# Head pairs of the second attention written out four at a time, softmax denominators inverted one stage earlier, and routing by smaller groups at the end

## The chip, the cores and the metric

The kernel runs on one core of a Trainium2 chip. The core has TensorE (PE, matmuls), VectorE (DVE), ScalarE (ACT), GpSimd (POOL) and SyncE (SP, which issues the plain DMA transfers). Each engine runs its own list of instructions in order; they wait for each other through semaphores. The metric is the device time of one execution in microseconds (us), the median of several runs.

## The reference

Two transformer layers with adaptive layer norm on x of shape 4 x 1024 x 128 (4 batches, 1024 tokens). Cut to what the change touches:

```
h = layernorm(x) * (1 + ca) + sa
# first attention: 16 heads of 8 columns, no softmax
scores = sum over 5 freqs of alpha * sin(2*pi*sim/freq + phi);  w = sigmoid(scores)
w = w / (sum(w) + 1e-10);  out = w @ v @ Wo + bo;  layernorm;  x = x + ga * out
# first experts: top 1 of 16, at most 256 tokens each, in order of the tokens
idx = argmax(softmax(h @ Wg + bg));  pos = running count of idx;  keep = pos < 256
buf[idx, pos] = h;  y = relu(buf @ W1 + b1) @ W2 + b2;  x = x + gb * y[idx, pos] * gate
# second attention: 16 heads of 64 columns, causal
weights = softmax(mask(q @ k.T / 8));  x = x + ga * (weights @ v) @ wo.T
# second experts: top 2 of 8, dense
```

## The kernel before

The program is a row of stages, each a block in which all five engines work and at whose end they meet: a first stage (norms, q, k, v of the first attention), the scores stage (`stage_scores0`), the output stage (`stage_mix0`), the 16 experts, a merge, the second attention (`stage_attention1`) and the tail (the second experts). The order of the work is written out by hand for each engine; nothing plans it at run time.

**Scores stage.** A loop over pairs of heads, 64 heads (4 batches x 16) in all. ScalarE takes the sines, VectorE sums them, TensorE makes the angles and, with the tanh of the sums, the products with v and a column of ones. Each head leaves in DRAM, in `NUM`, 8 rows of numerators and a row `HD0` with the denominator, for each of two query halves and two row groups `a`. VectorE copies the last head's product (`evacuate`, L723), SyncE stores it (L590), and the stage ends.

**Output stage.** 8 chunks of 512 tokens (`NC`), two to a batch. SyncE loads the denominators of all 64 heads (L791), the numerators of a chunk (L799) and ten constants (L802). VectorE adds both halves of the denominators, adds 2e-10 and inverts (L945, L948, L950). TensorE spreads the inverse over the rows of a chunk by a selection matrix (`share`, L818), VectorE multiplies (`divide`, L964), TensorE projects: first the bias bo (L824), then wo (L828). Then norm, residual, second norm and modulation (`hx`, L1008), transposes (L837), router logits (L848). A loop of 10 rounds k, written out, runs these steps for chunks k, k-1 and k-2 at once. Every second round routes a whole batch of 8 tiles of 128 tokens: `pick` (VectorE, 6 steps from L1029 on, the arg max), `count` (TensorE, running counts by matmul, L857 to L862), `place` (VectorE, 8 steps from L1044 on, the destination rows `sidx`). GpSimd scatters one tile of rows with each indirect DMA (L938), 32 in all, and the stage ends when the last has landed. Both routing steps of batches 0, 1 and 2 stand in one round (4, 6, 8); batch 3 follows behind the last round. VectorE and the three queues wait for all constants before they begin:

```
            pe.wait_ge(const_in, 16 * len(consts))
            share(0)
```

**Second attention.** Every engine runs a loop over 8 head pairs (`HP`); the body holds 32 steps t (`STEPS`), 8 for each of the 4 batches. A step computes the scores of 128 queries against their causal keys for two heads (L1491, L1496), its maxima (VectorE, L1664), exponentials (ScalarE, L1612), inverse sums and scaling (VectorE, GpSimd), transposes of step t-2 (L1512), products with v (L1527), and, as side work, either the projection of q, k, v of the next batch (L1460, L1463) or the output projection (L1472). The steps of a batch grow from 128 to 1024 keys. At t = 31 the next head pair's weights are in place, and the loop jumps back:

```
            with pe.Fori(0, HP) as i:
                for t in range(STEPS):
                    scores(i, t)
```

Of the kernel before, what the change touches and what calls it, by code (L numbers as in the profile page):

```python
# [7 lines left out]
ALU = mybir.AluOpType  # L8
# [512 lines left out]

SLOTS = 3
# [20 lines left out]
def stage_scores0(nc, g):  # L543
# [5 lines left out]
    with ExitStack() as ctx:  # L549
# [16 lines left out]
        stored = two(nc, g, "stored")  # L566
        block = ctx.enter_context(nc.Block())
# [3 lines left out]
        def _(sp):  # L571
# [33 lines left out]
            sp.wait_ge(stored[0], 16 + 64 * (NBH // 2))  # L605
            sp.wait_ge(stored[1], 16 + 64 * (NBH // 2 + 1))
# [104 lines left out]
        def _(v):  # L711
# [13 lines left out]
            with v.Fori(0, NBH // BODY) as i:  # L725
                for u in range(PER):
# [15 lines left out]
                    if u % GROUPS == 0:  # L742
                        evacuate((w - 1) % BODY, i * BODY + w, i)
            evacuate(BODY - 1, NBH, NBH // BODY)


def stage_mix0(nc, g):

    NE = TB * E0
    with ExitStack() as ctx:  # L750
        def sb(n, s, dt=F32):
            return ctx.enter_context(nc.sbuf_tensor(n, s, dt))
        num = sb("num", [P, 2, 2, QB])
        den = sb("den", [P, 2, QB])
        rden = sb("rden", [P, 3, QB])
        tot, aT = sb("tot", [P, 2, QB]), sb("aT", [P, 2, QB])
        wo, bo, sel = sb("wo", [P, D]), sb("bo", [1, 4, D]), sb("sel", [P, NC, P])
# [14 lines left out]
        (const_in, den_in, den_sum, den_eps, den_inv, tot_done, bcast, aT_done, o_mm, stats, aggr, veps, root, rinv, shifted,  # L772
# [3 lines left out]
                "const_in", "den_in", "den_sum", "den_eps", "den_inv", "tot_done", "bcast", "aT_done", "o_mm", "stats", "aggr",  # L776
# [4 lines left out]
        consts = [(wo[:], g.src["wo0"]), (sel[:], g.src["k_sel"]),  # L781
                  (bo[:], g.src["bo0"].rearrange("p (o d) -> p o d", o=1).to_broadcast([1, 4, D])),
                  (wg[:], g.src["wg0"]), (bg[:], g.src["bg0"].to_broadcast([P, E0])), (iot[:], g.src["k_iota16"]),
# [5 lines left out]
        def _(sp):  # L789
            heads = g.NUM[1:1 + NBH].rearrange("n (h a) r q -> (n h) a r q", a=2)  # L790
            sp.dma_start(den[:], heads[:, :, HD0, :]).then_inc(den_in, 16)  # L791
            for c in range(NC):
                b, qh = c // 2, c % 2
                rows = g.NUM[1 + H0 * b:1 + H0 * (b + 1)]
                if c >= 2:

                    sp.wait_ge(tot_done, c - 1)
                for a in range(2):
                    sp.dma_start(num[:, c % 2, a, :], rows[:, 2 * qh + a, 0:HD0, :]).then_inc(num_in[c % 2], 16)  # L799
                if c == 0:  # L800
                    for dst, src in consts:
                        sp.dma_start(dst, src).then_inc(const_in, 16)  # L802
# [9 lines left out]
        def _(pe):  # L812
            def share(c):

                pe.wait_ge(den_inv, 1)
                if c >= 2:
                    pe.wait_ge(aT_done, c - 1)
                nc.tensor.matmul(psb[:, c % 2, :], sel[:, c, :], rden[:, 2, :], start=True, stop=True).then_inc(bcast, 1)  # L818
# [21 lines left out]
            def score(c):  # L840

                b = c // 2
                pe.wait_ge(moved, c + 1)
                if c % 2 == 0 and b >= 2:
                    pe.wait_ge(picked, b - 1)
                for k in range(4):
                    t = 4 * (c % 2) + k
                    last = nc.tensor.matmul(psl[:, b % 2, E0 * t:E0 * (t + 1)], hTc[:, c % 2, P * k:P * (k + 1)], wg[:],  # L848
# [3 lines left out]
            def count(b):  # L852

                pe.wait_ge(gates, b)
                whole = psp[:, 0:NE].rearrange("p (t e) -> p t e", e=E0)
                for t in range(TB * b):
                    nc.tensor.matmul(whole, one[:], oneh[:, t:t + 1, :].to_broadcast([P, TB, E0]), start=(t == 0), stop=False,  # L857
                                     skip_group_check=True)
                pe.wait_ge(hot_done, b + 1)
# [1433 lines left out]
```

## Time and profile before

| | |
|---|---|
| median of 3 runs | 4636.36 us (4634.19 to 4637.3) |
| the profiled execution | 4638.66 us, span 4636.8 us |
| mean granted TensorE clock | 0.971 |
| busy, share of the span | PE 91%, DVE 85%, ACT 79%, POOL 16% |
| scores stage | to 2933 us |
| output stage | 2933.66 to 3044 us |
| experts and merge | 3044 to 3163 us |
| second attention | 3163.69 to about 4400 us |
| tail | to 4636.8 us |

The page cuts the span into 40 slices of 116 us. A digit is the busy share of an engine in tenths, for PEclk the granted TensorE clock:

```profile
PE   5999999999999999999999999668999999999988
DVE  6999999999999999999999999836666666666677
ACT  6999999999999999999999999425444444444465
PEclk7999999999999999999999999678999999999999
```

The scores stage fills slices 2 to 25 with all three engines near full. The dip at slices 26 to 28 is the output stage, the experts and the merge. From slice 29 on TensorE is full and the others are not. A row of the timeline below gives the start in us from the span's start, the duration, engine, line, operation, output<-inputs, shapes and how many instructions were merged; in brackets stands the idle time of the engine before it, and what ended it. "issue" is a wait for nothing that the profile shows.

### The profile page before, as it was taken

The page shows a single profiled execution, that of the slowest core. Times are in us where ns is not written, and L with a number is a line of the kernel's source. Part 1 is how long each engine was busy: PE and PEld are TensorE (multiplying, and loading weights), DVE is VectorE, ACT ScalarE, POOL GpSimd, SP SyncE. Part 2 cuts the span into 40 slices and gives each one's busy share as a digit, 9 for nine tenths or more (in the row PEclk, how much of TensorE's full clock was granted, in tenths as well). Part 3 has the DMA queues.
Part 4 walks back from the last instruction along what each step waited for, and adds up shares of the span by engine and source line. Part 5 has one row for each costly group of instructions (what it writes and reads, how often), then busy time and mean ns, then how long its engine had stood idle before and what let it go on. Part 6 is the DMA issues. An engine that isn't in the chain of part 4 may idle for free. (4 is left out here: it accounts for less than half of the span.)

```text
span 4636.8 us, 93667 instructions
## 1 busy us (share of the span) xinstructions
PE 4213.5 (91%) x31671; PEld 1766.2 (38%) x31673; DVE 3938.9 (85%) x4489; ACT 3679.3 (79%) x4726; POOL 720.2 (16%) x727
## 2 busy tenths in 40 slices
PE   5999999999999999999999999668999999999988
PEld 2333333333333333333333333354555555555555
DVE  6999999999999999999999999836666666666677
ACT  6999999999999999999999999425444444444465
POOL 0100000000000000000000000144444444444400
PEclk7999999999999999999999999678999999999999
DMA  6201101001011011011011010410000000000000
GB/s 236 92 29 39 35 31 40 33 33 40 31 35 39 30 37 38 29 39 37 29 40 34 32 40 27 129 56 13 4 3 3 2 4 3 3 2 4 16 8 12
DMA packets 75583, 160.77 MB, mean 35 GB/s; under 512 B 14189, under 2 KB 35533, under 8 KB 68465
## 3 DMA queue, kind: packets, MB, share of 16 engines
q1 hardware_dynamic: 73366, 154.37, 10.0%
q0 software_dynamic: 2048, 4.21, 0.3%
q8 instruction: 98, 1.61, 0.1%
q14 instruction: 71, 0.58, 0.0%
HBM read 124.71 MB, written 38.04 MB: 35 GB/s over the span
## 5 line engine op out<-in xcount | busy, mean ns | idle before, releaser
L704 ACT ACTIVATE wave<-ps_steps 128x1024 f32<-128x1024 f32 x2560 | 2485.8, 1447 | 2.2 <-PE ps_steps L660 2.2
L740 DVE SCALAR_TENSOR_TENSOR acc<-wave,acur,acc 128x2048 f32<-128x2048 f32 x1024 | 2409.9, 2353 | 49.7 <-ACT wave L704 13.5
L660 PE MATMUL ps_steps<-mrow,kneg 52*128 52x512 bf16 x5120 | 992.4, 384 | 59.7 <-ACT wave L704 50.9
L660 PE MATMUL ps_steps<-qst,kneg 52*128 52x512 bf16 x5120 | 971.9, 376 | 0.0
L660 PE MATMUL ps_steps<-mrow,kst 52*128 52x512 bf16 x5120 | 971.9, 376 | 0.0
L660 PE MATMUL ps_steps<-qst,kst 52*128 52x512 bf16 x5120 | 971.7, 376 | 0.0
L1612 ACT ACTIVATE pr<-ps_s,nb 128x640 f32<-128x640 f32 (+7 forms) x512 | 375.6, 738 | 558.5 <-DVE nb L1664 557.4
L1646 POOL TENSOR_TENSOR pr<-pr,ri 128x640 f32<-128x640 f32 (+7 forms) x512 | 578.4, 1148 | 663.7 <-DVE ri L1669 663.0
L1664 DVE TENSOR_REDUCE nb<-ps_s 128x1 f32<-128x640 f32 (+7 forms) x512 | 363.9, 752 | 357.2 <-PE ps_s L1496 357.2
L660 PEld LDWEIGHTS ps_steps<-mrow,kneg 52*128 52x128 bf16 x5120 | 245.4, 93 | 1044.5 <-ACT wave L704 1015.6
L692 ACT ACTIVATE wt<-acc 128x2048 f32<-128x2048 f32 x257 | 601.3, 2340 | 3.2 <-DVE acc L740 3.2
L616 POOL COPY vcur<-v 128x72 f32 (+1 forms) x64 | 32.2, 503 | 2680.1 <-PE psv L646 2680.1
L646 PE MATMUL psv<-wt,vcur 128*32 128x512 f32 x2056 | 274.7, 605 | 155.8 <-ACT wt L692 150.0
L1512 PE MATMUL ps_t<-ident,pr 128*128 128x128 f32 x2334 | 381.9, 287 | 13.5 <-DVE pt L1686 13.1
L1686 DVE COPY pt<-ps_t 128x512 f32<-128x512 f32 (+3 forms) x711 | 338.2, 500 | 46.1 <-PE ps_t L1512 40.8
L660 PEld LDWEIGHTS ps_steps<-qst,kst 52*128 52x128 bf16 x5120 | 249.4, 94 | 303.8 <-issue 0.8
L660 PEld LDWEIGHTS ps_steps<-mrow,kst 52*128 52x128 bf16 x5120 | 249.4, 94 | 303.3 <-issue 0.8
L1491 PE MATMUL ps_s<-qk 64*128 64x512 f32 (+3 forms) x1536 | 319.3, 520 | 34.6 <-issue 23.4
L1512 PEld LDWEIGHTS ps_t<-ident,pr 128*128 128x128 f32 x2334 | 263.3, 143 | 185.1 <-issue 90.3
L736 DVE TENSOR_SCALAR acc<-wave,acur 128x2048 f32<-128x2048 f32 x256 | 329.7, 1288 | 2.4 <-ACT wave L704 2.4
L1527 PE MATMUL ps_o<-pt,vt 128*64 128x512 f32 (+3 forms) x1576 | 315.4, 507 | 0.2 <-DVE cT L1697 0.2
L660 PEld LDWEIGHTS ps_steps<-qst,kneg 52*128 52x128 bf16 x5120 | 252.2, 95 | 25.8 <-issue 0.5
(277 smaller groups left out, 2874.1 us busy)
## 6 DMA issues: line engine op xcount, KB each, us to landing
qst<-qs SPq DMA_DIRECT2D x128, 240.0 KB
qst<-qs SPq DMA_DIRECT2D x128, 160.0 KB
qs<-qp SPq DMA_DIRECT2D x20, 768.0 KB, 6.8
qst<-qs SPq DMA_DIRECT2D x128, 80.0 KB
w<-in_w SPq DMA_DIRECT2D x32, 256.0 KB
ks<-kp SPq DMA_DIRECT2D x4, 1536.0 KB, 10.1
kst<-ks SPq DMA_DIRECT2D x128, 48.0 KB
kneg<-ks SPq DMA_DIRECT2D x128, 48.0 KB
```

Of the source, the lines that this page charges most:

```text
L660: last = nc.tensor.matmul(ps[:, slot[m], a, :], k, q, start=start, stop=stop, skip_group_check=True)
L692: nc.scalar.activation(wt[:], acc[:, b], ACT.Tanh, scale=0.5).then_inc(tanhs, 1)
L704: nc.scalar.activation(wave[:, f, qh, :, :], ps[:, slot[m], :, :], ACT.Sin, scale=TURN).then_inc(sines, 1)
L736: nc.vector.tensor_scalar(total, wave[:, f], acur[:, w, f:f + 1], None, ALU.mult).then_inc(sums, 1)
L740: nc.vector.scalar_tensor_tensor(out=total, in0=wave[:, f], scalar=acur[:, w, f:f + 1], in1=total, op0=ALU.mult, op1=ALU.add).then_inc(sum ...
L1491: nc.tensor.matmul(ps_s[:, hh, col, 0:hi - c], qk[lo:lo + HD1, b % 2, 0, P * q:P * (q + 1)], qk[lo:lo + HD1, b % 2, 1, c:hi], start=True, ...
L1512: last = nc.tensor.transpose(ps_t[:, n % 2, k, :], pr[:, s % NP, hh, P * j:P * (j + 1)], g.ident[:])
L1527: last = nc.tensor.matmul(ps_o[lo:lo + HD1, c:QB], vt[:, b % 2, j, lo:lo + HD1], pT[h][:, hh, j, c:QB], start=(j == 0), stop=(j == n - 1), ...
L1612: nc.scalar.activation(pr[:, t % NP, hh, 0:W], src, ACT.Exp, bias=nb[:, t % NP, hh:hh + 1], accum_out=rs[:, t % NP, hh:hh + 1]).then_inc(e ...
L1646: nc.gpsimd.tensor_tensor(pr[:, t % NP, hh, 0:W], pr[:, t % NP, hh, 0:W], ri[:, t % NP, hh:hh + 1].to_broadcast([P, W]), ALU.mult).then_in ...
L1664: nc.vector.tensor_reduce(nb[:, t % NP, hh:hh + 1], src, AX.X, ALU.max, negate=True).then_inc(shift, 1)
L1686: ins = nc.vector.tensor_copy(pT[h][:, hh, js[0]:js[-1] + 1, P * (q % 4):P * (q % 4 + 1)], ps_t[:, n % 2, k:k + len(js), :])
```

## The change

1. The loops of the second attention run over 2 rounds; in each, 4 head pairs stand written out, with `i = r * ROUND + u`. This holds for all five engines.
2. The denominators of the first 48 heads (96 rows), the numerators of chunks 0 and 1 and the selection matrix are loaded in the scores stage, before the last head's loads, and VectorE inverts these denominators there between its last sum and the last `evacuate`. They lie in the memory of `kp`, which the first stage used, so `kp` now lives longer. The last batch's denominators are loaded and inverted in the output stage, folded to 128 rows of 128, in round 2, and moved to their place by a DMA. wo and bo are loaded first and waited for apart from the other constants.
3. Routing goes by five parts: three batches, and the last batch in two chunks of 4 tiles. `pick` stands at the end of rounds 3, 5 and 7, `place` in the middle of rounds 4, 6 and 8; `count` stands earlier in TensorE's rounds.

```diff
@@ scores stage, SyncE
+            for w in range(BODY):
+                sp.wait_ge(stored[w], 16 + 64 * (NBH // BODY - 1))
+            heads = g.NUM[1:1 + NBH].rearrange("n (h a) r q -> (n h) a r q", a=2)
+            sp.dma_start(g.den[0:EARLY_ROWS], heads[0:EARLY_ROWS, :, HD0, :]).then_inc(early_in, 16)
+            for qh in range(2):
+                for a in range(2):
+                    sp.dma_start(g.num[:, qh, a, :], g.NUM[1:1 + H0, 2 * qh + a, 0:HD0, :]).then_inc(early_in, 16)
+            sp.dma_start(g.sel, g.src["k_sel"]).then_inc(early_in, 16)
             next_head(0, NBH - BODY, H0 - BODY)
...
@@ scores stage, VectorE
+            v.wait_ge(early_in, 96)
+            nc.vector.scalar_tensor_tensor(out=total, in0=first, scalar=float(L), in1=total, op0=ALU.add, op1=ALU.add).then_inc(den_steps, 1)
+            v.wait_ge(den_steps, 1)
+            nc.vector.tensor_scalar(total, total, 2e-10, None, ALU.add).then_inc(den_steps, 1)
+            v.wait_ge(den_steps, 2)
+            nc.vector.reciprocal(g.rden[0:EARLY_ROWS], total).then_inc(den_steps, 1)
             evacuate(BODY - 1, NBH, NBH // BODY)
+            v.wait_ge(den_steps, 3)
@@ output stage, SyncE
+    PARTS = ((0, TB), (TB, 2 * TB), (2 * TB, 3 * TB), (3 * TB, 3 * TB + 4), (3 * TB + 4, NT))
...
+            sp.dma_start(wo[:], g.src["wo0"]).then_inc(wo_in, 16)
+            sp.dma_start(bo[:], g.src["bo0"].rearrange("p (o d) -> p o d", o=1).to_broadcast([1, 4, D])).then_inc(wo_in, 16)
             heads = g.NUM[1:1 + NBH].rearrange("n (h a) r q -> (n h) a r q", a=2)
-            sp.dma_start(den[:], heads[:, :, HD0, :]).then_inc(den_in, 16)
-            for c in range(NC):
+            for a in range(2):
+                sp.dma_start(last_den[:, a, :], heads[EARLY_ROWS:, a, HD0, :].rearrange("p (j n) -> p j n", n=P)).then_inc(den_in, 16)
+            for dst, src in consts:
+                sp.dma_start(dst, src).then_inc(const_in, 16)
+            for c in range(2, NC):
...
+                if c == 4:
+                    sp.wait_ge(den_steps, 3)
+                    sp.dma_start(rden[EARLY_ROWS:, :].rearrange("p (j n) -> p j n", n=P), last_den[:, 2, :]).then_inc(den_out, 16)
@@ output stage, TensorE
-            pe.wait_ge(const_in, 16 * len(consts))
             share(0)
+            pe.wait_ge(wo_in, 32)
             for k in range(NC + 2):
                 if k < NC:
                     project(k)
+                if k >= 4 and k % 2 == 0:
+                    count((k - 4) // 2)
                 if k + 1 < NC:
                     share(k + 1)
                 if k >= 2:
                     turn(k - 2)
+                if k == 2:
+                    pe.wait_ge(const_in, 16 * len(consts))
+                if k == NC + 1:
+                    count(3)
+                if k >= 2:
                     score(k - 2)
-                if k >= 4 and k % 2 == 0:
-                    count((k - 4) // 2)
-            count(B - 1)
+            count(4)
@@ output stage, VectorE
-            v.wait_ge(const_in, 16 * len(consts))
             total(0)
             for k in range(NC + 2):
                 if k < NC:
                     divide(k)
                 if k >= 2:
                     modulate(k - 2)
+                if k == NC + 1:
+                    pick(3)
                 if 1 <= k <= NC:
                     spread_x(k - 1)
                 if k < NC:
                     spread_o(k)
-                if k >= 4 and k % 2 == 0:
-                    pick((k - 4) // 2)
                 if 1 <= k <= NC:
                     invert(1, k - 1, xroot, xrinv, xshifted)
+                if k >= 4 and k % 2 == 0:
+                    place((k - 4) // 2)
+                if k == NC + 1:
+                    place(3)
                 if k + 1 < NC:
                     total(k + 1)
                 if k < NC:
                     invert(0, k, root, rinv, shifted)
-                if k >= 4 and k % 2 == 0:
-                    place((k - 4) // 2)
-            pick(B - 1)
-            place(B - 1)
+                if k == 2:
+                    invert_last()
+                    v.wait_ge(const_in, 16 * len(consts))
+                if k >= 3 and k % 2 == 1 and k < NC:
+                    pick((k - 3) // 2)
+            pick(4)
+            place(4)
@@ second attention, TensorE; the other engines alike
-            with pe.Fori(0, HP) as i:
-                for t in range(STEPS):
-                    scores(i, t)
...
+            with pe.Fori(0, HP // ROUND) as r:
+                for u in range(ROUND):
+                    i = r * ROUND + u
+                    for t in range(STEPS):
+                        scores(i, t)
```

TensorE at the end of a head pair's 32 steps, before: `ps_t` are the transposes, `ps_o` the products with v, `ps_s` the scores, `ps_side` the side work. L1548 is the loop.

```order
L1527 MATMUL ps_o<-pt,vt 64x384 x2
L1509 REGISTER_ALU
L1512 MATMUL ps_t<-ident,pr 128x128 x4
L1548 REGISTER_ALU
L1548 COMPARE_AND_BRANCH
```

The same place after the change, between the first and the second pair of a round:

```order
L1573 MATMUL ps_o<-pt,vt 64x384 x2
L1555 REGISTER_ALU
L1558 MATMUL ps_t<-ident,pr 128x128 x4
L1531 ISA
L1537 MATMUL ps_s<-qk 128x128 x2
L1542 MATMUL ps_s<-msk,idm 128x128 x4
```

The loop's count and branch are gone from there; the next pair's first scores follow the transposes.

VectorE from the end of the scores loop into the output stage, before (`acc` are the sums, `obuf` the last head's product, `rden` the denominators, `tot` the added numerators, `aT` the divided chunk):

```order
L725 COMPARE_AND_BRANCH
L723 COPY obuf<-psv 128x512
L549 UNCONDITIONAL_BRANCH
L942 UNCONDITIONAL_BRANCH
L945 SCALAR_TENSOR_TENSOR rden<-den 128x512
L948 TENSOR_SCALAR rden<-rden 128x512
L950 RECIPROCAL rden<-rden 128x512
L955 SCALAR_TENSOR_TENSOR tot<-num,vsum 128x512
L964 TENSOR_TENSOR aT<-tot,psb 128x512
```

And after; what reads and writes in `kp` are the new denominators and numerators:

```order
L736 COMPARE_AND_BRANCH
L757 SCALAR_TENSOR_TENSOR kp<-kp 96x512
L759 TENSOR_SCALAR kp<-kp 96x512
L761 RECIPROCAL kp<-kp 96x512
L734 COPY obuf<-psv 128x512
L550 UNCONDITIONAL_BRANCH
L976 UNCONDITIONAL_BRANCH
L992 SCALAR_TENSOR_TENSOR tot<-kp,vsum 128x512
L1001 TENSOR_TENSOR aT<-tot,psb 128x512
```

The three steps stand now ahead of the last copy of the scores stage, on 96 rows.

VectorE in round 8 of the output stage, before (`hx` is the modulated input, `lg` and `oneh` belong to `pick`, `cand` and `sidx` to `place`):

```order
L1008 TENSOR_TENSOR hx<-hx,bc 128x4x128
L993 TENSOR_TENSOR o<-o,bc 128x512
L997 TENSOR_TENSOR x<-x,o 128x512
L968 BN_STATS mst<-x 128x6 x4
L971 BN_AGGR mmv<-mst 128x2 x4
L973 TENSOR_SCALAR msd<-mmv 128x4
L1029 TENSOR_TENSOR lg<-psl,bg 128x128
L1030 TENSOR_REDUCE rcol<-lg 128x8
L1031 TENSOR_TENSOR ex<-lg,rcol 128x128
L1033 SCALAR_TENSOR_TENSOR low<-ex,iot 128x128
L1035 TENSOR_REDUCE rcol<-low 128x8
L1036 TENSOR_TENSOR oneh<-iot,rcol 128x128
```

And after, from the last step of `pick` in round 7:

```order
L1074 TENSOR_TENSOR oneh<-iot,rcol 128x128
L1043 TENSOR_TENSOR hx<-hn,bc 128x4x128
L1045 TENSOR_TENSOR hx<-hx,bc 128x4x128
L1030 TENSOR_TENSOR o<-o,bc 128x512
L1034 TENSOR_TENSOR x<-x,o 128x512
L1005 BN_STATS mst<-x 128x6 x4
L1008 BN_AGGR mmv<-mst 128x2 x4
L1010 TENSOR_SCALAR msd<-mmv 128x4
L1016 RECIPROCAL msd<-msd 128x4
L1018 SCALAR_TENSOR_TENSOR msd<-mmv,msd 128x4
L1083 TENSOR_TENSOR cand<-psp,oneh 128x128
```

`pick` of batch 2 has left the round for the one before, and its `place` follows the inversion of chunk 7's deviation.

## Rows read from the trace of the kernel before

**Rows 1.** Waits of TensorE, 3160 to 4420: total us, times, longest.
```profile
PE ps_s L1491 <- issue: 23.4, 7, 3.5
```

**Rows 2.** TensorE's timeline, first jump and a seam: start, us, what [idle before].
```profile
3311.97 0.66 PE L1512 MATMUL ps_t<-ident,pr 128*128 128x128 f32 x4 [0.34 <-DVE pt L1686]
3316.16 0.80 PE L1491 MATMUL ps_s<-qk 64*128 64x128 f32 x4 [3.53 <-issue]
...
3391.98 0.49 PE L1491 MATMUL ps_s<-qk 64*128 64x128 f32 x4
```

**Rows 3.** Timeline of TensorE: first scores of other batches.
```profile
3239.01 0.49 PE L1491 MATMUL ps_s<-qk 64*128 64x128 f32 x4
...
3275.81 0.49 PE L1491 MATMUL ps_s<-qk 64*128 64x128 f32 x4
...
3735.16 0.49 PE L1491 MATMUL ps_s<-qk 64*128 64x128 f32 x4
...
3815.16 0.49 PE L1491 MATMUL ps_s<-qk 64*128 64x128 f32 x4
...
4272.66 0.49 PE L1491 MATMUL ps_s<-qk 64*128 64x128 f32 x4
```

**Rows 4.** Stretches: length, TensorE busy (instructions), granted clock, DMA share, GB/s.
```profile
3275.80:3312.60 36.80, 36.17 (x229) 1.00 0.00 1
3316.20:3322.20 6.00, 6.00 (x28) 0.60 0.01 3
3322.20:3328.50 6.30, 6.30 (x45) 1.00 0.00 0
```

**Rows 5.** Instruction queues, 3312-3317 then 200-2900: packets, MB, share of engines.
```profile
q8 instruction: 2, 0.03, 3.1%
...
q14 instruction: 3, 0.02, 0.0%
```

**Rows 6.** Timeline of all engines, end of the scores stage.
```profile
2925.99 1.91 ACT L692 ACTIVATE wt<-acc 128x2048 f32<-128x2048 f32 x1 [3.06 <-DVE acc L740]
...
2929.95 0.69 DVE L723 COPY obuf<-psv 128x512 f32<-128x512 f32 x1 [4.00 <-PE psv L646]
...
2933.67 0.63 SPq L791 DMA_DIRECT2D den<-numd  x1
```

**Rows 7.** Timeline of all engines, start of the output stage.
```profile
2938.32 0.69 DVE L945 SCALAR_TENSOR_TENSOR rden<-den 128x512 f32<-128x512 f32 x1 [7.68 <-DMA den<-numd]
...
2939.51 3.35 DVE L950 RECIPROCAL rden<-rden 128x512 f32<-128x512 f32 x1
...
2943.17 2.07 PE L818 MATMUL psb<-rden,sel 128*128 128x512 f32 x2 [13.29 <-DMA oneb<-in_k_one]
...
2947.17 2.08 PE L828 MATMUL pso<-wo,aT 128*128 128x128 f32 x8
...
2949.29 0.89 DVE L968 BATCH_NORM_STATS2 mst<-pso 128x6 f32<-128x128 f32 x4 [3.25 <-PE pso L828]
```

**Rows 8.** Groups of the page: once per head of the first attention.
```profile
L616 POOL COPY vcur<-v 128x72 f32 (+1 forms) x64 | 32.2, 503 | 2680.1 <-PE psv L646 2680.1
```

**Rows 9.** DMA issues: size each, median us to landing.
```profile
wo<-in_wo SPq DMA_DIRECT2D x9, 64.0 KB, 2.2
```

**Rows 10.** Timeline of all engines, end of the output stage.
```profile
3010.51 0.69 DVE L1006 TENSOR_TENSOR hx<-hn,bc 128x512 f32<-128x512 f32 x1 [1.34 <-ACT hn L896]
...
3017.89 0.29 DVE L1044 TENSOR_TENSOR cand<-psp,oneh 128x128 f32<-128x128 f32 x1 [1.11 <-PE psp L862]
...
3019.86 1.16 POOL L938 DMA_INDIRECT rowsd<-hx,sidx  x1 [6.45 <-DVE sidx L1052]
...
3024.69 0.29 DVE L1029 TENSOR_TENSOR lg<-psl,bg 128x128 f32<-128x128 f32 x1 [3.78 <-PE psl L848]
...
3029.33 0.17 DVE L1052 TENSOR_TENSOR sidx<-rcol,tokid 128x8 uint32<-128x8 f32 x1
...
3039.11 0.96 POOL L938 DMA_INDIRECT rowsd<-hx,sidx  x1 [0.30 <-issue]
```

More of the change, by code:

```diff
@@ L840, in score @@
             def score(c):
-                b = c // 2
+                p = part_of(c)
                 pe.wait_ge(moved, c + 1)
-                if c % 2 == 0 and b >= 2:
-                    pe.wait_ge(picked, b - 1)
+                if 4 * c == PARTS[p][0] and p >= 2:
+                    pe.wait_ge(picked, p - 1)
                 for k in range(4):
-                    t = 4 * (c % 2) + k
-                    last = nc.tensor.matmul(psl[:, b % 2, E0 * t:E0 * (t + 1)], hTc[:, c % 2, P * k:P * (k + 1)], wg[:],
+                    t = 4 * c - PARTS[p][0] + k
+                    last = nc.tensor.matmul(psl[:, p % 2, E0 * t:E0 * (t + 1)], hTc[:, c % 2, P * k:P * (k + 1)], wg[:],
@@ L849, in score, with count @@
                                             start=True, stop=True)
                 last.then_inc(logits, 1)
[L852 to L857, printed above, removed]
-                                     skip_group_check=True)
-                pe.wait_ge(hot_done, b + 1)
-                nc.tensor.matmul(whole, tri[:], oneh[:, TB * b:TB * (b + 1), :], start=(b == 0), stop=False, skip_group_check=True)
-                for t in range(TB - 1):
-                    last = nc.tensor.matmul(whole[:, t + 1:, :], one[:], oneh[:, TB * b + t:TB * b + t + 1, :].to_broadcast(
-                        [P, TB - 1 - t, E0]), start=False, stop=(t == TB - 2), skip_group_check=True)
+            def count(p):
+                lo, hi = PARTS[p]
+                n = hi - lo
+                pe.wait_ge(gates, p)
+                whole = psp[:, 0:n * E0].rearrange("p (t e) -> p t e", e=E0)
+                for t in range(lo):
+                    nc.tensor.matmul(whole, one[:], oneh[:, t:t + 1, :].to_broadcast([P, n, E0]), start=(t == 0), stop=False,
+                                     skip_group_check=True)
+                pe.wait_ge(hot_done, p + 1)
+                nc.tensor.matmul(whole, tri[:], oneh[:, lo:hi, :], start=(p == 0), stop=False, skip_group_check=True)
+                for t in range(n - 1):
+                    last = nc.tensor.matmul(whole[:, t + 1:, :], one[:], oneh[:, lo + t:lo + t + 1, :].to_broadcast(
+                        [P, n - 1 - t, E0]), start=False, stop=(t == n - 2), skip_group_check=True)
@@ L1731, in turn_over @@
                                                op0=ALU.mult, op1=ALU.mult).then_inc(shifted, 1)
-            with v.Fori(0, HP) as i:
-                for t in range(STEPS):
-                    shifts(i, t)
-                    for c in range(max(2, chunks[(t - LAG) % STEPS])):
-                        if c < chunks[(t - LAG) % STEPS]:
-                            move(i, t, c)
-                        if c < 2:
-                            invert(i, t, c)
-                        if c == 0 and t % 4 == 0:
-                            add_wo(i, t, t)
-                        if c == 1 and t % 4 == 1:
-                            take(i, t, t - 4)
+            with v.Fori(0, HP // ROUND) as r:
+                for u in range(ROUND):
+                    i = r * ROUND + u
+                    for t in range(STEPS):
+                        shifts(i, t)
+                        for c in range(max(2, chunks[(t - LAG) % STEPS])):
+                            if c < chunks[(t - LAG) % STEPS]:
+                                move(i, t, c)
+                            if c < 2:
+                                invert(i, t, c)
+                            if c == 0 and t % 4 == 0:
+                                add_wo(i, t, t)
+                            if c == 1 and t % 4 == 1:
+                                take(i, t, t - 4)
             for t in range(6):
```

228 lines of the change are left out of this document (123 added, 105 removed).

## The prediction

> **What bounds the kernel now.** I read the 40 slices of the page first, then the time table of each stage that the change touches. Three stretches matter; each is bounded by something else.
>
> The second attention (3163 to 4383 us) is bounded by TensorE. It is 8 head pairs of 4 batches each, and every batch starts with the only score matmuls that are 128 wide, so their starts are a ruler. From 3239.01 to 3275.81 is one batch, 36.80 us [rows 3]; every batch that follows another batch takes 36.80, to 0.01 us. TensorE is busy 36.17 us of such a batch [rows 4], and at the seam to the next it goes on without a pause: the 128-wide scores at 3391.98 have no wait in front of them [rows 2]. The exception is the jump back of the loop. The last transposes of head pair 0 start at 3311.97 and take 0.66, the scores of pair 1 come at 3316.16, after 3.53 us of "issue", a time in which TensorE waited for nothing that the profile shows [rows 2]. There are 7 such waits, 23.4 us in all [rows 1]. Behind the first the clock is low too: granted 0.60 over the 6.00 us that follow, most of it at the lower of its two levels (1.2 of 2.4 GHz), and 1.00 from 3322.20 on [rows 4]. That batch takes 3355.17 - 3316.16 = 39.01 instead of 36.80.
>
> The start of the first attention's output stage is bounded by a string of loads and VectorE. The last copy of the scores stage starts at 2929.95 and the next stage's first load at 2933.67 [rows 6]. Then TensorE does nothing until 2943.17, when the last of ten constants has landed; the output projection's second part starts at 2947.17 and VectorE reads it at 2949.29 [rows 7]. From there to the end of the chunks VectorE hardly waits: it is the bound.
>
> The end of that stage is bounded by GpSimd: it issues its last 16 scatters without a pause from 3019.86 to 3039.11, 1.28 us apart, because the indices of batch 2 come only then (it had waited 6.45) [rows 10].
>
> **The change part by part.**
>
> *Head pairs written out.* Of 7 jumps one stays (after pair 3). The order of TensorE's instructions shows nothing else between two pairs, and per pair the same number of matmuls and a register instruction less. What all 7 jumps cost together, wait and low clock: from 3275.81 (batch 3 of pair 0) to 4272.66 (batch 1 of pair 7) are 996.85 us for 26 batches [rows 3]; 26 x 36.80 = 956.80; so 40.05. The jump that stays lies between 3735.16 and 3815.16 [rows 3]: 80.00 - 2 x 36.80 = 6.40. Saved: 40.05 - 6.40 = **33.65 us**. Of it 6 x 3.34 = 20.1 are the waits themselves [rows 1], the other 13.6 the slow batches behind them. Nothing is late next: at a seam inside a pair, which is what every seam becomes, the same instructions of VectorE, ScalarE and GpSimd stand around it and cost nothing. The 36.80 also holds all waits for weights, since wo is awaited in batch 1 and the next projection weights in batch 3.
> Could the wait move into the straight code? Code is fetched during the whole pair, and at the jump in a burst: 2 packets on queue 8 between 3312 and 3317, while from 200 to 2900 us, in a loop with a shorter body, no packet passes on queue 8 and 3 on queue 14 [rows 5]. Inside a pair these fetches cost nothing (36.80 each), so I price straight code at 0. Bounds: 0 saved (the wait recurs once per pair wherever it is) to 33.65 and the 6.40 too, 40.05.
> The row shows 3.34 us of wait and a low clock behind it. The Trainium skill (Runtime: NRT & Kernel Launch, Instruction fetch mechanics) says that instructions are prefetched strictly in sequence, and that a taken branch to code outside the window held makes the engine wait for a fetch. By the page alone the branch costs its fetch, 6 x 3.34 = 20.1; by the rows of time 33.65, which I take.
>
> *Denominators.* VectorE now does the three steps (2938.32 to 2939.51 plus 3.35: 4.54 us [rows 7]) after its last sum, while ScalarE and TensorE do the last tanh and product. VectorE is free there from the start of that tanh, 2925.99, until the copy at 2929.95 [rows 6]: 3.96 us of cover for 4.54. The copy slips by 0.55, and with it the stage's start, to 2934.2. The six early loads (denominators, four of numerators, the selection matrix: 1.9 MB) stand in SyncE's queue behind the store of head 60's result and before the load of the last head. A head lasts some 43 us (GpSimd, once per head, waits 2680.1 us in 63 times [rows 8]), and the load waits until head 62 has begun, so they have about half a head of cover: 0.
>
> *Start of the stage.* The share matmul waits for nothing and starts at 2934.2. The bias matmul waits for wo and bo, issued first and second: bo goes out 0.65 later and lands some 2.2 after (the median of wo's loads [rows 9]), 2937.1. The projection's second part comes 2.0 later (from the share at 2943.17 to it at 2947.17 are two matmuls, share and bias, of 2.0 each [rows 7]): 2939.1, against 2947.17. **8.05 us** earlier, with the slip taken in. If bo landed at once, the share's 2.0 would set it: 8.9; if it took as long as the denominators' load (2933.67 to 2938.32 [rows 6, 7]), 5.7. Numerators of chunk 2 go out at about 2940 and, with that same 4.65, land by 2945; VectorE wants them some 8 us after its first statistics, at 2949: hidden.
>
> *Last batch's denominators.* Three more VectorE steps in round 2, on 128x128 instead of 128x512. VectorE is the bound, so they count: between 4.54 / 4 = 1.1 and 1.9 us, I take **+1.4**. SyncE waits for them before the weights of chunk 4; the expert weights are wanted 60 us later.
>
> *Routing.* pick moves to the end of a round, place into the middle of the next; VectorE's work is the same until round 7. There pick(2) fills the 1.34 us that VectorE waited at 3010.51, and place(2) no longer waits 1.11 for the counts [rows 10]; of these 2.45 us some 0.7 are lost to the modulation that now starts behind pick(2), which gives the indices of batch 2 1.75 us earlier. GpSimd then works 16 x 1.28 = 20.5 us without a gap if the later indices come in time. Pick, count and place of batch 3 take 4.8 us today (3024.69 to 3029.33 and 0.17 [rows 10]). Twice that for two chunks, 1.4 for the modulation between and some 2.1 for the counts of earlier tiles, which no longer run ahead, make 13.1 from the indices of batch 2 to the last ones; GpSimd wants those after 12 x 1.28 = 15.4, so the two halves hide behind the scatters. **-1.75**, between 0 and -2.5. A pick may wait up to 1 us for logits in rounds 3, 5 and 7, since it now stands right behind their matmuls: +0.3.
>
> **The sum.** 33.65 + 8.05 - 1.4 + 1.75 - 0.3 = 41.75. The profiled execution took 4638.66 (span 4636.8); 4638.66 - 41.75 = 4596.9. The median of the three runs is 2.3 lower (4636.36), so 4594.6; I say **4594.6 us**.
>
> **The rivals.**
> B, *only the waits go*: a batch that begins a pair stays slow, say because its work and not the wait makes it slow. For it: the trace of before has no pair that begins without an interruption. Against: the low clock ends 6 us after each wait and the same matmuls then run as elsewhere. Saved 20.1 + 8.1 = 28.2: 4608. That is also what the Trainium skill's rule on branches (Instruction fetch mechanics) would give, read alone; the rows bear its wait out and show more behind it.
> C, *the wait is not the jump's*: it comes wherever so many instructions have been used up, and once per pair also in straight code. Against: a pair begins exactly at the jump, and the wait is at no other place. Only the other stage gains: 4636.4 - 8.1 = 4628.3, within 0.2% of before.
> D, *straight code overtakes its fetch*: without the jump's refill TensorE runs dry once in every batch. Each time costs 40.05 / 7 = 5.72; 32 batches have 31 seams, 177 instead of 40: 4636 + 137 - 8 = 4765. It decides from the ninth dry spell on (7 x 5.72 + 8.1 = 48.2). Against: three batches in a row run today without any.
>
> **How the numbers follow.** Forecast 0.85, B 0.08, C 0.04, D 0.03. The forecast's own range: 30 to 36 from the attention, 5.5 to 9.5 from the other stage, so 4591 to 4601. Towards B it reaches 4608; 4588 is the low end (the jump that stays made cheaper, or bo landing at once). Faster by over 0.2% (9.3 us, about what a measurement of this kernel can tell from no change): forecast and B, 0.93; within: C, 0.04; slower: D, 0.03.
>
> **What would show it.** Right: one "issue" wait before the 128-wide scores instead of 7, some 3.4 us; 31 starts of them 36.80 apart but for the one behind that wait; the attention stage some 34 us shorter; the first 128x512 share matmul within 1 us of the stage's first load, VectorE's first statistics some 8 us after it rather than 15.6; GpSimd's last 16 scatters without a gap. Wrong: "issue" waits inside the written-out pairs (C, D), a slow batch without a wait before it (B), SyncE's early loads running into the last head's, or GpSimd idle before its last four scatters.

## The result, and the profile after

The changed kernel takes 4595.4 us (median of four runs, 4590.2 to 4597.1) against 4635.3 for the kernel before on the same chip: a ratio of 0.991, 95% interval 0.9898 to 0.9922, 39.9 us less. The forecast was 4594.6. The profiled execution took 4596.46, with a span of 4594.6.

The waits of TensorE in the second attention (3160 to 4380 us: total us, times, longest) now have one of "issue" where [rows 1] had seven:

```profile
PE ps_s L1537 <- issue: 3.4, 1, 3.4
```

TensorE's timeline of the changed kernel, first at the end of head pair 0, then at the jump that stays:

```profile
3305.58 0.66 PE L1558 MATMUL ps_t<-ident,pr 128*128 128x128 f32 x4 [0.34 <-DVE pt L1738]
3306.22 0.49 PE L1537 MATMUL ps_s<-qk 64*128 64x128 f32 x4
...
3747.24 0.66 PE L1558 MATMUL ps_t<-ident,pr 128*128 128x128 f32 x4 [0.34 <-DVE pt L1738]
3751.30 0.80 PE L1537 MATMUL ps_s<-qk 64*128 64x128 f32 x4 [3.40 <-issue]
```

The seam of pair 0 is now a seam like any other: 3305.58 to 3306.22 is 0.64 us, where [rows 2] had 4.19. The jump that stays looks as its seven forerunners did. From the first 128-wide scores of the stage (3156.28) to the last (4305.61) are 1149.33 us; before, 1182.57: 33.24 gone.

The start of the first attention's output stage, all engines, weight loads left out:

```profile
2927.19 1.91 ACT L703 ACTIVATE wt<-acc 128x2048 f32<-128x2048 f32 x1 [3.06 <-DVE acc L751]
...
2928.25 3.35 DVE L761 RECIPROCAL kp<-kp 96x512 f32<-96x512 f32 x1
...
2931.52 0.62 DVE L734 COPY obuf<-psv 128x512 f32<-128x512 f32 x1
...
2935.28 2.04 PE L845 MATMUL psb<-kp 96*128 96x512 f32 x2 [4.20 <-PEq L550]
...
2937.63 2.07 PE L851 MATMUL pso<-bo,ones 1*128 1x512 f32 x2 [0.30 <-DMA bo<-in_bo]
...
2941.74 0.89 DVE L1005 BATCH_NORM_STATS2 mst<-pso 128x6 f32<-128x128 f32 x4 [3.61 <-PE pso L855]
```

The last tanh of the scores stage starts 1.20 later than in [rows 6] (2927.19 against 2925.99), which is drift: over the traces of the four kernels here without the early loads it starts between 2925.99 and 2926.93, over nine with them (`scores_long` aside) between 2925.49 and 2927.19. From that tanh to VectorE's first statistics are now 14.55 us where [rows 6, 7] have 23.30: 8.75 less, against 8.05 forecast. The inversion runs beside the tanh, and the copy starts 4.33 behind the tanh's start instead of 3.96, a slip of 0.37 for the 0.55 expected. The bias matmul waited only 0.30 for its load.

The end of the same stage, GpSimd's timeline (first and last of its 16 scatters without a gap) and the last indices on VectorE's:

```profile
3013.86 1.35 POOL L972 DMA_INDIRECT rowsd<-hx,sidx  x1 [5.14 <-DVE sidx L1091]
...
3022.74 0.16 DVE L1091 TENSOR_TENSOR sidx<-rcol,tokid 128x4 uint32<-128x4 f32 x1
...
3033.18 0.96 POOL L972 DMA_INDIRECT rowsd<-hx,sidx  x1 [0.30 <-issue]
```

The last scatter starts 91.44 us behind the first statistics; in [rows 7, 10] it was 89.82. So 1.62 of what the start won is lost again in the rounds, where the forecast had 0.05 the other way. Where it is lost, VectorE's timeline says:

```profile
2975.52 0.18 DVE L1016 RECIPROCAL msd<-msd 128x4 f32<-128x4 f32 x1 [0.73 <-ACT msd L947]
...
2995.89 0.18 DVE L1016 RECIPROCAL msd<-msd 128x4 f32<-128x4 f32 x1 [1.67 <-ACT msd L947]
```

The two waits are for a root on ScalarE, and each stands in a round in which TensorE has a batch's counting ahead of the transposes. This is tested below.

Four pieces make the difference of the two spans, 42.2: the attention 33.24; what follows the first scores of the last batch 1.55 (290.54 against 288.99); from ScalarE's last tanh of the scores stage to the attention's first scores 8.6; less the drift of 1.2.

### The profile page after: what moved, and what is told of

Read it like the earlier page. It is cut to its first block and busy times, and to the rows that moved or that the text cites. A ratio compares the mean times of both kernels' runs of the same rounds, so it can differ in the third digit from the quotient of the medians.

```text
span 4594.6 us, 93687 instructions
## 1 busy us (share of the span) xinstructions
PE 4205.0 (92%) x31701; PEld 1762.2 (38%) x31701; DVE 3941.9 (86%) x4506; ACT 3679.5 (80%) x4726; POOL 721.6 (16%) x727
## 5 line engine op out<-in xcount | busy, mean ns | idle before, releaser
L671 PE MATMUL ps_steps<-mrow,kneg 52*128 52x512 bf16 x5120 | 992.6, 384 | 59.7 <-ACT wave L715 50.9
L671 PE MATMUL ps_steps<-qst,kneg 52*128 52x512 bf16 x5120 | 971.9, 376 | 0.0
L671 PE MATMUL ps_steps<-mrow,kst 52*128 52x512 bf16 x5120 | 971.8, 376 | 0.0
L671 PE MATMUL ps_steps<-qst,kst 52*128 52x512 bf16 x5120 | 971.8, 376 | 0.0
L671 PEld LDWEIGHTS ps_steps<-mrow,kneg 52*128 52x128 bf16 x5120 | 245.4, 93 | 1044.5 <-ACT wave L715 1015.6
L1738 DVE COPY pt<-ps_t 128x512 f32<-128x512 f32 (+3 forms) x711 | 338.6, 501 | 39.9 <-PE ps_t L1558 34.1
L671 PEld LDWEIGHTS ps_steps<-qst,kst 52*128 52x128 bf16 x5120 | 249.3, 94 | 303.8 <-issue 0.8
L671 PEld LDWEIGHTS ps_steps<-mrow,kst 52*128 52x128 bf16 x5120 | 249.3, 94 | 303.4 <-issue 0.8
L671 PEld LDWEIGHTS ps_steps<-qst,kneg 52*128 52x128 bf16 x5120 | 252.2, 95 | 26.0 <-issue 0.8
```

Of the source, the lines that this page charges most:

```text
L671: last = nc.tensor.matmul(ps[:, slot[m], a, :], k, q, start=start, stop=stop, skip_group_check=True)
L1738: ins = nc.vector.tensor_copy(pT[h][:, hh, js[0]:js[-1] + 1, P * (q % 4):P * (q % 4 + 1)], ps_t[:, n % 2, k:k + len(js), :])
```

## The experiments

All are given as a ratio to the kernel before on the same chip, or as a difference from the changed kernel's 4595.4. The runs come from several chips, on which the kernel before has medians from 4633.8 to 4635.3, and the intervals reach 4 to 7 us to either side, so sizes of a few us between two changed kernels are read from the traces.

**The halves apart.** `unroll_only` is the kernel before with the attention's loops of all engines written out four pairs at a time; `stage_only` is the changed kernel with those loops as they were.

```diff
-            with pe.Fori(0, HP) as i:
+            with pe.Fori(0, HP // ROUND) as r:      # ROUND = 4; so on SP, ACT, POOL, DVE too
+                for u in range(ROUND):
+                    i = r * ROUND + u
```

> The kernel before, with only the second attention written out four head pairs at a time (all five engines). Theory (each of the six removed jumps costs TensorE a fetch wait and a batch at a low clock): 33 to 34 us less than before, about 4602, a ratio of 0.9928. Rival (the two halves of the change are not independent, the stage in between gives or takes several us through the clock or the code's place): off by 3 us or more from that. One wait of 3.4 us is left before the 128-wide scores.

> The changed kernel with the second attention's loops as before (8 rounds of one pair). Theory: only the earlier denominators, the early constants and the new routing order are left, worth 7.1 us up to GpSimd's last scatter and 8.1 by the row of the profile after; 7 to 10 us less than before, about 4627. Rival: the stage's gain in the profile after came from elsewhere (the entry of the attention, the tail), then under 5 us. Seven waits of 3.3 us stay before the 128-wide scores.

Measured: 4601.98 (0.993, 0.9914 to 0.9947), 32.2 less than before, and 4624.88 (0.9979, 0.997 to 0.9989), 9.3 less. Together 41.5, the whole within its interval. In `stage_only` the seven waits are back, but the batches behind them took 39.53, 38.36, 36.80, 36.80, 38.38, 39.53 and 38.29: the slow batch often follows a jump, not always. The clock tells them apart. The 6 us behind the first three waits (length, busy time of each engine with its instructions, granted clock, DMA share, GB/s):

```profile
3308.13:3314.13 6.00, 6.00 (x24) 3.52 (x25) 2.77 (x8) 0.81 (x4) 0.80 (x2) 0.50 0.02 4
3461.05:3467.05 6.00, 6.00 (x34) 3.79 (x36) 3.10 (x9) 1.41 (x5) 1.03 (x3) 0.72 0.02 4
3612.90:3618.90 6.00, 6.00 (x43) 3.80 (x44) 4.39 (x13) 2.23 (x9) 0.92 (x3) 1.00 0.02 4
```

Granted 0.50, the batch takes 39.53; 0.72, 38.36; 1.00, 36.80. So it goes in the kernel before too, from 0.50 and batches of 39.5 to 39.7 up to 0.73 and 38.34. The extra time of a batch is the low clock. Why the clock fell behind some waits and not behind others stays open: the waits ahead of these three are 3.52, 2.95 and 3.06 long.

**Whose jump?** The loops of five engines are written out. `tensor_only` does that for TensorE alone, `others_only` for all but TensorE.

> The kernel before, with only TensorE's loop of the second attention written out four pairs at a time; VectorE, ScalarE, GpSimd and SyncE keep their loop of 8 rounds with its jumps. Theory (only TensorE's jump is on the path; the others' jumps hide, as they wait for TensorE's scores anyway): the same gain as with all engines, 33 us, 4602. Rival (every engine's jump costs a fetch of about 3 us, and TensorE's is only the first that is seen): half of it or less, 4618 or more, and waits of TensorE for VectorE or ScalarE of up to 3 us at the seams of the pairs.

> The kernel before, with the loops of VectorE, ScalarE, GpSimd and SyncE written out four pairs at a time and TensorE's as before. Theory: no change, within 2 us of before, all seven waits of 3.3 us kept. Rival (the wait is for another engine's jump that the profile does not show): a gain of 10 us or more.

Measured: 4621.88 (0.9972, 0.9962 to 0.9983), only 12.3 less, and 4636.46 (1.0001, 0.9992 to 1.0011), nothing. So neither half alone gives the 32: 12.3 + 0 against 32.2. In `tensor_only` the theory fell and its rival came; `others_only` went as the theory said. All engines around the end of pair 0 in `tensor_only`, rows picked:

```profile
3314.33 0.49 PE L1492 MATMUL ps_s<-qk 64*128 64x128 f32 x4
...
3317.35 0.49 DVE L1667 TENSOR_REDUCE nb<-ps_s 128x1 f32<-128x128 f32 x2 [2.88 <-issue]
3317.68 0.37 ACT L1615 ACTIVATE pr<-ps_s,nb 128x128 f32<-128x128 f32 x1 [2.43 <-DVE nb L1667]
...
3318.50 0.66 PE L1513 MATMUL ps_t<-ident,pr 128*128 128x128 f32 x4 [1.10 <-DVE pt L1689]
...
3319.82 0.44 PE L1513 MATMUL ps_t<-ident,pr 128*128 128x128 f32 x2 [0.67 <-DVE pt L1689]
```

TensorE passes the seam without a wait, as it should. But VectorE jumps too: its reduction of scores that stand ready comes only after 2.88 us of "issue", and TensorE then waits 1.10 and 0.67 for a copy queued behind it. The list of waits has the whole of it: six such waits of VectorE beside one of TensorE.

```profile
DVE nb L1667 <- issue: 17.4, 6, 3.0
...
PE ps_s L1492 <- issue: 3.3, 1, 3.3
```

The six batches behind these seams take 38.76 to 40.49, 16.9 us over six times 36.80. Three of them, at 38.8 or so, have TensorE's waits alone; behind the waits of the other three, at 40.4 or so, the granted clock is low as well (0.72 from 3469.50 to 3475.50). In the kernel before these jumps are made while TensorE waits in its own, so they don't show; take TensorE's away and they do.

**Is the slow batch the jump's, or the pause's?** `seam_wait` has no jump at the six seams, but a wait of TensorE for a small load that starts behind the last transposes of a pair.

```diff
+                    if u:
+                        pe.wait_ge(seam, r * (16 * (ROUND - 1)) + 16 * u)
```

> The changed kernel, and at the six seams between pairs that it writes out TensorE waits for a small transfer (an 8 KB load that SyncE issues when TensorE has done the last transposes of the pair), with no jump. It shows what an idle time of that length costs by itself. Theory (the slow batch comes from the idle time, which lowers the granted clock, and not from the jump): waits of 2 to 3.5 us, a granted clock near 0.5 to 0.6 in the 6 us behind each, batches of 38.3 to 39.7 us behind them, together 4 to 6 us a seam and 24 to 36 us in all, about 4625. Rival (the batch behind a jump is slow because its first instructions arrive late, not because of the clock): only the waits are added, 12 to 21 us, the batches stay at 36.8.

Measured: 4616.88 (0.9959, 0.9944 to 0.9974), 21.5 more than the changed kernel. The waits, and the clock of the first and second 6 us behind one of them:

```profile
PE ps_s L1542 <- DMA scrap<-in_b: 10.5, 6, 1.8
...
3307.50:3313.50 6.00, 5.99 (x34) 3.37 (x36) 3.19 (x9) 1.41 (x5) 2.21 (x3) 0.72 0.00 0
3313.50:3319.50 6.00, 6.00 (x42) 3.49 (x40) 4.88 (x13) 3.00 (x9) 1.23 (x2) 1.00 0.01 3
```

Pauses of 1.71 to 1.78 are enough: each of the six is followed by a stretch granted 0.72, part of it at 1.2 GHz, and by a batch of 38.36 to 38.39, 1.6 us too long. Six times wait and slow batch (1.75 + 1.58) make 20, and the attention is 20.2 longer in the trace. The low clock needs no jump, only a pause. The sizes missed: the waits were meant to be 2 to 3.5 us and the clock 0.5 to 0.6, which would have made 24 to 36 us. So a seam with the full 3.4 us was not made without a jump; that the jumps' 0.50 comes from the longer pause is likely, but not shown, as 0.72 and 1.00 follow such pauses too.

**Is it the length of the body?** The scores stage runs 32 rounds and shows no wait at its jumps. `scores_long` writes two of its rounds out in each on TensorE: 16 rounds, so 15 jumps back instead of 31.

```diff
-            with pe.Fori(0, NBH // BODY) as i:
+            with pe.Fori(0, NBH // BODY // 2) as ii:
+                for half in range(2):
+                    i = ii * 2 + half
```

> The changed kernel, with TensorE's loop of the scores stage (first attention) two rounds long: 16 jumps instead of 32, over a body of twice the length (about 2560 matmuls and weight loads instead of 1280). Before, that loop fetched no code at all. Theory (what a jump costs hangs on whether the body's start is still held on the chip; a body longer than what is held is fetched anew at each jump): packets on the instruction queues between 200 and 2900 us, a wait of some 3 us of TensorE at each of 15 jumps, in part hidden by the angles it has worked ahead, 15 to 40 us slower than the changed kernel. Rival (the wait belongs to any jump whatever its length, and was hidden in the scores stage): half the jumps, so no slower, within 2 us, and still next to no packets.

Measured: 4667.54 (1.0069, 1.0054 to 1.0084): fewer jumps, and 72 us slower than the changed kernel, more than the expectation's top. The attention's first scores come at 3230.77 instead of 3156.28, and the last tanh of the scores stage at 3002.03 instead of 2927.19: all of it is lost there. The instruction queues between 200 and 2900 us, `scores_long` first, then the changed kernel (packets, MB, share of 16 engines):

```profile
q8 instruction: 210, 3.44, 0.5%
```

```profile
q8 instruction: 1, 0.02, 0.0%
```

210 is 14 packets for each of the 15 jumps in that stretch; the shorter body is never fetched again. TensorE's waits of "issue" in that stretch, of which the changed kernel has none, and the 6 us behind one of them:

```profile
PE ps_steps L671 <- issue: 36.1, 17, 3.1
...
475.60:481.60 6.00, 6.00 (x30) 2.19 (x32) 3.28 (x2) 2.63 (x3) 0.00 (x0) 0.50 0.01 3
```

Waits of 2.6 to 3.1 us come in most rounds, one round of 180 us apart, and a low clock behind them, as in the attention. A body of about 1,400 matmuls and weight loads (20,480 matmuls at L671, as many weight loads, and the products, over 32 rounds) jumps for nothing; of twice as many it costs 74.8 / 15 = 5.0 us a time. An attention pair, some 1,850, lies above that edge, and so do two and four pairs: the wait is 3.2 to 3.5 us with one, two or four of them in the body (`before`, `pairs2`, the changed kernel), and 2.9 to 3.9 over all traces.

**How many pairs in a round?** `pairs2` and `pairs8` set ROUND to 2 and 8.

> The changed kernel with two head pairs written out in four rounds instead of four in two: 3 jumps instead of 1. Theory (a price per jump of 5.7): 11.4 us more than the changed kernel, about 4607, three waits of 3.4. Rival (a longer body makes each jump dearer, or a shorter one cheaper): off from 11.4 by 3 us or more.

> The changed kernel with all eight head pairs written out, no jump inside the attention. Theory: the last wait of 3.4 us and its slow batch go too, 5.7 us less than the changed kernel, about 4589.5. Rival (a program that long pays for it elsewhere, at the stage's entry or in the tail): less than 3 us or nothing.

Measured: 4608.16 (0.994, 0.9924 to 0.9955), 12.8 more than with four, from two jumps more. In the traces the attention is 12.3 longer, 6.2 for each, near the forecast's 6.40. And 4594.97 (0.9913, 0.9899 to 0.9926): not the 5.7 less that was expected but no gain, though the last jump and its wait are gone. The starts of the 128-wide scores show why: batches take 36.94 us instead of 36.80, so 31 x 0.14 = 4.3 us come back. Two single runs ask which engine does that: `pairs8_act4` and `pairs8_pe4` are `pairs8` with ScalarE's or TensorE's loop kept at two rounds of four.

> Eight pairs written out on every engine with no jump, save ScalarE, which keeps two rounds of four. With all engines written out the batches took 36.94 us and not 36.80. If that comes from ScalarE's instructions (their waits against constants instead of registers), the batches here are 36.80 again, with one slower batch behind ScalarE's jump by 2 to 4 us, and the time is 4590 to 4594. If it comes from another engine, they stay at 36.94.

> Eight pairs written out on every engine with no jump, save TensorE, which keeps two rounds of four, the wait at its jump among them (3 to 4 us). If the 0.14 us a batch comes from TensorE's instructions, the batches here are 36.80; if from another engine, 36.94 and the time is 4597 to 4600.

Measured: with ScalarE kept at two rounds 4586.2, below the 4590 to 4594 expected, batches of 36.80 and one of 38.11 behind its jump; with TensorE kept, 4601.6, 1.6 above the range, and 36.94. So the 0.14 comes with ScalarE's straight code of eight pairs. How is open. All that the timelines of `pairs8` and the changed kernel show is that ScalarE's first exponential of a batch starts 1.03 behind the 128-wide scores instead of 0.97, with VectorE's reduction at the same 0.64 in both (`pairs8` first, then the changed kernel):

```profile
3305.53 0.49 PE L1537 MATMUL ps_s<-qk 64*128 64x128 f32 x4
...
3306.56 0.37 ACT L1662 ACTIVATE pr<-ps_s,nb 128x128 f32<-128x128 f32 x1
...
3342.47 0.49 PE L1537 MATMUL ps_s<-qk 64*128 64x128 f32 x4
```

```profile
3306.22 0.49 PE L1537 MATMUL ps_s<-qk 64*128 64x128 f32 x4
...
3307.19 0.37 ACT L1662 ACTIVATE pr<-ps_s,nb 128x128 f32<-128x128 f32 x1
...
3343.03 0.49 PE L1537 MATMUL ps_s<-qk 64*128 64x128 f32 x4
```

`pairs8_act4` is the lowest time of all, 9 under the changed kernel, but from one run. Its span, 4584.4, is 10.2 under the changed kernel's, and the trace has the pieces: the seam in the middle costs 1.3 instead of 5.7 (4.4 less), the first batch takes 36.80 instead of 39.52 (2.7), the stage begins 2.7 earlier and the tail is 0.4 shorter. The jump is the edit's doing. The first batch is not: it goes by the clock behind the wait ahead of the stage, granted 1.00 here and in `unroll_only` (36.81), 0.69 before (38.52) and 0.50 in the changed kernel (39.52). These waits are 1.85 to 2.38 us long, and why the clock falls behind one and not behind another is not settled. So 2.7 of the 10.2 may be luck.

**The counting, and the routing by chunk.** `count_late` moves one call on TensorE's list of the changed kernel; `old_routing` goes back to routing by four chunks with all its calls in their old places, and keeps the rest.

```diff
                 if k < NC:
                     project(k)
-                if k >= 4 and k % 2 == 0:
-                    count((k - 4) // 2)
                 if k + 1 < NC:
                     share(k + 1)
                 if k >= 2:
                     turn(k - 2)
+                if k >= 4 and k % 2 == 0:
+                    count((k - 4) // 2)
```

> The changed kernel, with one thing moved in the routing rounds: the partial sums for a chunk's counts stand behind the shares and transposes of their round on TensorE's list instead of ahead of them. Theory: the changed kernel loses 1.6 us in these rounds, because in every second round the counts wait for the one-hots while a transpose stands behind them, the scaled copies and the root on ScalarE come late, and VectorE's inverse waits for the root (0.73 and 1.67 us at 2975.5 and 2995.9 us of its span). Expected then: both waits of VectorE for the root gone or under 0.3 us, the first scatter of the second batch 1 to 2 us earlier against the rows' start, and a median 1 to 2 us under the changed kernel's 4595.4. Rival: POOL's scatters and the landing of rows set the end of the stage whatever VectorE does there, and the median stays within 0.6 us of it.

> The changed kernel with the routing by batch of four chunks, as in the kernel before, and its counting and picking in their old places; the early denominators and the written-out attention stay. Theory: the routing by chunk at the end and its new places are worth little, because the last indices are ready 5 us before POOL asks for them in the changed kernel, and its rounds lose 1.6 us; expected 4592.5 to 4596.5, that is the same as the changed kernel or up to 3 us below. Rival: routing by chunk is what lets the last scatters start when POOL is free, and without it the picks of the last four chunks come after the last scatter but four: POOL then waits 3 to 6 us ahead of the last four chunks and the time is 4598 to 4602.

Measured: 4592.58 (0.9909, 0.9893 to 0.9924) and 4594.49 (0.9912, 0.9898 to 0.9925). As times, neither can be told from the changed kernel. The stage itself can be read more finely, from VectorE's first statistics to the first of the 16 scatters without a gap, which both have too. VectorE's waits for the root in `count_late`:

```profile
2964.92 0.18 DVE L1016 RECIPROCAL msd<-msd 128x4 f32<-128x4 f32 x1 [0.24 <-ACT msd L947]
...
3007.73 0.18 DVE L1016 RECIPROCAL msd<-msd 128x4 f32<-128x4 f32 x1 [0.27 <-ACT msd L947]
```

and the first of those scatters, in `count_late` and in `old_routing`:

```profile
3010.10 1.25 POOL L972 DMA_INDIRECT rowsd<-hx,sidx  x1 [5.25 <-DVE sidx L1091]
```

```profile
3011.81 1.16 POOL L970 DMA_INDIRECT rowsd<-hx,sidx  x1 [6.45 <-DVE sidx L1089]
```

The 0.73 and 1.67 are gone; what is left are these 0.24 and 0.27. With the statistics at 2940.72 and 2939.99 the distances are:

| kernel | statistics to scatter, us |
|---|---|
| before | 70.57 |
| `old_routing` (early denominators, routing as before) | 71.82 |
| changed | 72.12 |
| `count_late` | 69.38 |

The denominators of the last batch cost 71.82 - 70.57 = 1.25, near the 1.45 that their three steps take on VectorE's timeline of `old_routing`. The new routing as it was written loses 0.30; with the counts behind the transposes it wins 2.44. The rival that GpSimd sets the end whatever VectorE does falls: its string of scatters starts when the indices come, 2.74 earlier, and the first matmul of the experts, which needs the rows, starts 2.84 earlier behind the same statistics. The dearer rival of `old_routing`, a gap ahead of the last four chunks, doesn't come either: in all four kernels 16 scatters follow each other.

## Why the prediction was right, and where it was not

- **The attention's 33.65: right, measured 33.24.** One jump kept and six gone: `pairs2` gives 6.2 for each of two more, near the 6.40 read from [rows 3]. Some of the closeness is luck: the jump that stays cost 5.66 with its clock, 0.74 less than priced, and the stage's first batch took 39.52 instead of 38.52, by the clock again. Straight code costs nothing: the batches stay at 36.80 or 36.81, so rivals C and D fall. B falls too: batches at the written-out seams take 36.80 with no wait ahead.
- **A gap in its working: whose jump.** The sum gave the wait to TensorE's jump alone and asked of the other engines only what stands around a seam inside a pair. VectorE's jump costs 2.9 us as well and lay hidden under TensorE's. It was right only because the change writes out every engine; had it been TensorE alone, the same working would have said 33.65, and 12.3 came.
- **The 13.6 of slow batches: right in sum and in cause, too even in its price.** The prediction laid them to the low clock behind the wait, and it is that: `seam_wait` makes it with a pause of 1.7 us and no jump. But the clock was read behind one jump only, and the seven were priced by their mean. In the kernel before it was granted 0.50 to 0.73; in `stage_only` two of the seven batches behind a jump had 1.00 and took 36.80, and three took some 38.3.
- **The start of the stage, 8.05: measured 8.75.** The copy slipped 0.37, not 0.55, and bo landed within 0.30 us of the share's end rather than 2.2 after its issue and 0.65: between the forecast's middle and its "landed at once".
- **The last denominators, 1.4: 1.25.** Right.
- **The routing, -1.75 and 0.3: the step that failed.** It measured +0.30 in sum. The step counted what VectorE would do in each round and took the root as ready; it did not follow TensorE's list, where the counting had moved ahead of the transposes that ScalarE needs for its copies and root. The order shown ahead of the prediction was VectorE's. With that one call moved, 2.44 come, against 1.75 - 0.3 = 1.45 in the forecast and within its bound of 2.5. Nor did it ask whether the last batch needs to be halved at all: the last indices are ready at 3022.90 and GpSimd wants them at 3028.13, and `old_routing` did without. Its margin is thin, though: all eight last indices are ready at 3021.45, and the ninth scatter starts at 3022.20. Whether the earlier start of `count_late` could be had without the halves no run shows.
- **The low end was argued from "the jump that stays made cheaper".** Taking it away gave nothing in `pairs8`, since something else came in with it, and 9 us in the single run of `pairs8_act4`, 2.7 of them from the first batch's clock.
- **Errors that met.** 0.4 less in the attention, 1.6 lost in the rounds against 0.05 won, and a drift of 1.2 ahead of the stage, stand against 0.7 more at the start, 1.1 from rows landing faster behind the last scatter, and a tail shorter by 1.55. The tail is not explained: one product group took 3.14 us before and 1.94 after, which is a clock that was lower once, and the expert stage drifts by up to 1 us in either direction. The changed code doesn't reach it.

## What to carry to other kernels

Before a loop is written out, look at every engine's jump: each can have its own cost (3.3 us on TensorE, 2.9 on VectorE, 1.3 that showed of ScalarE's in a single run), and the one that shows hides the others. Count the clock with the wait: behind a pause of 1.7 to 3.5 us TensorE lost up to 2.9 us more. A body that is long enough to be refetched wants few rounds; one that isn't, wants to stay short: writing two rounds out in one lost 72 us. When a producer's call is moved on one engine's list, read what now stands behind it there, and who waits for that.

## What the runs showed of the hardware

- A loop body of some 1,400 matmuls and weight loads on TensorE was never fetched again, one of some 1,850 or 2,800 in each round, with a wait of 2.6 to 3.9 us at most jumps and a mean price of 5.0 to 6.2 a jump with the clock behind it. The Trainium skill (Runtime: NRT & Kernel Launch, Instruction fetch mechanics) has a taken branch outside the window wait for its fetch: the traces agree, with 14 packets on queue 8 a round in `scores_long` and 10 for the second head pair of the kernel before.
- VectorE, with its much shorter list, waited 2.9 us at its jump (17.4 in 6).
- A pause of 1.71 to 1.78 us between matmuls was followed by 0.72 of granted clock over 6 us, six times of six; pauses of 0.3 between batches were not followed by a lower clock. Behind pauses of 2.9 to 3.9 us at jumps it was 0.50, 0.72 or 1.00 and a few values between, without an order that the lengths explain. The length of a batch follows it: 1.00, 36.80 us; 0.72, 38.3 to 38.4; 0.50, 39.5 to 39.7.
- Straight code of eight pairs on ScalarE made every batch 0.14 us longer than two rounds of four. The cause is open.
